# Second attention with fp16 projections, second mixture with its normalization over two turns

### What does this kernel compute?

```python
# second attention, x is a layer-normed h, B=16, N=1024, D=64, S=H=128
norm = jnp.linalg.norm(x, axis=-1, keepdims=True) * jax.lax.rsqrt(jnp.float32(d))
xn = x / jnp.maximum(norm, EPS) * g
uv = jax.nn.silu(jnp.einsum('bnd,de->bne', xn, W_uv) + b_uv)
u, v, base = uv[..., :H], uv[..., H:2 * H], uv[..., 2 * H:]
q = base * gamma[0] + beta[0]
k = base * gamma[1] + beta[1]
qk = jnp.einsum('bns,bms->bnm', q, k) * jax.lax.rsqrt(jnp.float32(S))
attn = jnp.square(jax.nn.relu(qk))
gated = u * jnp.einsum('bnm,bmh->bnh', attn, v)
out = jnp.einsum('bnh,hd->bnd', gated, W_o) + b_o
# second mixture: each batch goes to two experts, with one pair of weights per batch
h = jax.nn.gelu(jnp.einsum('nd,edf->enf', xf, W1) + b1[:, None, :], approximate=False)
y = jnp.einsum('enf,efd->end', h, W2) + b2[:, None, :]
out = jnp.einsum('ne,end->nd', w_dense, y).reshape(B, S, D)
out = _layer_norm(out + x, gamma, beta)
```

### Which lines change?

Second attention: the weights are loaded twice, into partitions 0 to 63 and 64 to 127, scaled by WS = 64 and split into an fp16 high and an fp16 low part. xn is copied beside itself, so that the transposes give it on both halves of the partitions; ScalarE writes all of it as fp16, and VectorE replaces the lower half by what the rounding left. Projections become fp16 matmuls over 128 rows. The biases of base and u go into the activations, the bias of v comes from a third matmul of ones with a 128-row matrix in which two rows are not zero. The operands move from turns 1 to 4 to turns 2 to 5, the output projection from turn 5 to 1, its addition and the mean from turn 6 to 1, the split of q and k is shared between turns 4 and 5, and the variance moves to turn 6. Second mixture: the part of the normalization from the variance on is done one body later, with one more body at the end and a new signal `z_free`.

```diff
@@ attention1_weights
-    w.uv = w.tensor("wuv", [D + 1, 3 * S1], (lambda t: t[0:D, :], wuv), (lambda t: t[D:D + 1, :], buv.unsqueeze(0)))
+    w.uv = w.tensor("wuv", [P, 3 * S1], (lambda t: t[UPPER, :], wuv), (lambda t: t[LOWER, :], wuv))
+    w.bu = w.tensor("buv_u", [P, 1], (whole, buv[0:S1].unsqueeze(1)))
+    w.bb = w.tensor("buv_base", [P, 1], (whole, buv[2 * S1:3 * S1].unsqueeze(1)))
...
@@ emit_attention1, gpsimd
+                    nc.gpsimd.tensor_copy(xn[:, :, D:2 * D], x).then_inc(xn_ready.sem, 1)
+                for at in ([b - 1] if has_prev else []) + ([b] if b is not None and not has_next else []):
+                    pool.wait_ge(mean_done.sem, mean_done.take())
+                    nc.gpsimd.tensor_tensor(centred[:, :, :], batch(h_sb, at), wide(batch(mean, at), D),
+                                            ALU.subtract).then_inc(centred_done.sem, 1)
+                if has_next:
                     for i in range(2):
...
-                for at in ([b - 1] if has_prev else []) + ([b] if b is not None and not has_next else []):
...
@@ tensor
-                        last = nc.tensor.transpose(pps[0:D, t * P:(t + 1) * P], xn[:, t, :], ident[:, :])
+                        last = nc.tensor.transpose(pps[:, t * P:(t + 1) * P], xn[:, t, :], ident[:, :])
                 elif kind == "v":
                     for t in range(TILES):
-                        last = nc.tensor.matmul(pps[:, t * P:(t + 1) * P], xT[:, t * P:(t + 1) * P],
-                                                w_sb[:, S1:2 * S1], start=True, stop=True)
+                        for n, (left, right) in enumerate(((xs[:, t * P:(t + 1) * P], uvh[:, S1:2 * S1]),
+                                                           (xs[:, t * P:(t + 1) * P], uvl[:, S1:2 * S1]),
+                                                           (ones[:, :], bv2[:, :]))):
+                            last = nc.tensor.matmul(pps[:, t * P:(t + 1) * P], left, right, start=(n == 0),
+                                                    stop=(n == 2))
                 else:
                     col = 0 if kind == "u" else 2 * S1
                     for j in range(2):
-                        last = nc.tensor.matmul(pps[:, j * HALF:(j + 1) * HALF], w_sb[:, col:col + S1],
-                                                xT[:, j * HALF:(j + 1) * HALF], start=True, stop=True)
+                        cols = slice(j * HALF, (j + 1) * HALF)
+                        first = nc.tensor.matmul(pps[:, cols], uvh[:, col:col + S1], xs[:, cols], start=True, stop=False)
+                        last = nc.tensor.matmul(pps[:, cols], uvl[:, col:col + S1], xs[:, cols], start=False, stop=True)
...
-                    if has_next and 1 <= m <= 4:
-                        operand(("xT", "base", "u", "v")[m - 1])
-                    if m == 5 and has_prev:
+                    if m == 1 and has_prev:
                         project()
+                    if has_next and 2 <= m <= 5:
+                        operand(("xT", "base", "u", "v")[m - 2])
@@ vector
-                    if m == 4 and has_next:
-                        dve.wait_ge(base_done.sem, base_done.take())
-                        for i in range(2):
-                            nc.vector.tensor_scalar(full[i][:, :], base[:, :], gb[:, i:i + 1], gb[:, i + 2:i + 3],
-                                                    ALU.mult, ALU.add)
-                            nc.vector.tensor_scalar(high[i][1 - par][:, :], base[:, :], gb[:, i:i + 1],
-                                                    gb[:, i + 2:i + 3], ALU.mult, ALU.add).then_inc(split.sem, 1)
-                    if m == 6 and has_prev:
+                    if m == 1 and has_prev:
                         add_projection(b - 1)
                         measure_mean(b - 1)
-                if has_prev:
-                    measure_variance(b - 1)
+                    if m == 2 and has_next:
+                        dve.wait_ge(xs_high.sem, xs_high.take())
+                        nc.vector.tensor_tensor(xs[LOWER, :], pps[LOWER, :], xs[LOWER, :],
+                                                ALU.subtract).then_inc(p_free.sem, 1)
+                    if m in (4, 5) and has_next:
+                        i = m - 4
+                        if i == 0:
+                            dve.wait_ge(base_done.sem, base_done.take())
+                        nc.vector.tensor_scalar(full[i][:, :], base[:, :], gb[:, i:i + 1], gb[:, i + 2:i + 3],
+                                                ALU.mult, ALU.add)
+                        nc.vector.tensor_scalar(high[i][1 - par][:, :], base[:, :], gb[:, i:i + 1],
+                                                gb[:, i + 2:i + 3], ALU.mult, ALU.add).then_inc(split.sem, 1)
+                    if m == 6 and has_prev:
+                        measure_variance(b - 1)
@@ scalar
+                    if m == 4 and has_prev:
+                        square()
...
-                            nc.scalar.activation(xT[0:D, :], pps[0:D, :], ACT.Copy).then_inc(p_free.sem, 1)
...
+                            nc.scalar.activation(xs[:, :], pps[:, :], ACT.Copy).then_inc(xs_high.sem, 1)
...
@@ emit_experts, gpsimd
+                if prev2:
+                    pool.wait_ge(var_ready.sem, var_ready.take())
+                    nc.gpsimd.tensor_tensor(rstd[:, :], zv[par][:, :], half[:, :], ALU.pow).then_inc(rstd_ready.sem, 1)
                 if ahead:
                     gather(par, i + 2)
-                if prev:
-                    pool.wait_ge(var_ready.sem, var_ready.take())
-                    nc.gpsimd.tensor_tensor(rstd[:, :], zv[nxt][:, :], half[:, :], ALU.pow).then_inc(rstd_ready.sem, 1)
-                    pool.wait_ge(z_ready.sem, z_ready.take())
-                    nc.gpsimd.tensor_tensor(batch(h_sb, i - 1), batch(h_sb, i - 1), z[nxt][:, :, :],
-                                            ALU.add).then_inc(h_ready.sem, 1)
                 if next:
                     pool.wait_ge(b2_ready.sem, b2_ready.take())
                     nc.gpsimd.tensor_tensor(base[nxt][:, :, :], batch(y_all, i + 1), shared(b2s[nxt][:, :], TILES),
                                             ALU.add).then_inc(base_ready.sem, 1)
+                if prev2:
+                    pool.wait_ge(z_ready.sem, z_ready.take())
+                    nc.gpsimd.tensor_tensor(batch(h_sb, i - 2), batch(h_sb, i - 2), z[par][:, :, :],
+                                            ALU.add).then_inc(h_ready.sem, 1)
+                    pool.drain().then_inc(z_free.sem, 1)
@@ vector
+                if prev2:
+                    dve.wait_ge(squared.sem, squared.take())
+                    link(nc.vector.reduce_sum(zv[par][:, :], sq[:, :, :], AX.X))
+                    nc.vector.tensor_scalar(zv[par][:, :], zv[par][:, :], 1.0 / D, EPS, ALU.mult,
+                                            ALU.add).then_inc(var_ready.sem, 1)
                 if prev:
                     zb, mb = z[nxt][:, :, :], zm[:, :]
+                    dve.wait_ge(z_free.sem, z_free.take())
...
-                if prev:
-                    dve.wait_ge(squared.sem, squared.take())
-                    link(nc.vector.reduce_sum(zv[nxt][:, :], sq[:, :, :], AX.X))
-                    nc.vector.tensor_scalar(zv[nxt][:, :], zv[nxt][:, :], 1.0 / D, EPS, ALU.mult,
-                                            ALU.add).then_inc(var_ready.sem, 1)
+                if prev2:
+                    zb = z[par][:, :, :]
                     link(nc.vector.tensor_tensor(zb, zb, shared(weights.gamma[:, :], TILES), ALU.mult))
                     dve.wait_ge(rstd_ready.sem, rstd_ready.take())
```

More of the change, by code:

```diff
@@ L126, in attention1_weights @@
     w = Weights(ctx, nc, "a1")
-    w.uv = w.tensor("wuv", [D + 1, 3 * S1], (lambda t: t[0:D, :], wuv), (lambda t: t[D:D + 1, :], buv.unsqueeze(0)))
+    w.uv = w.tensor("wuv", [P, 3 * S1], (lambda t: t[UPPER, :], wuv), (lambda t: t[LOWER, :], wuv))
+    w.bu = w.tensor("buv_u", [P, 1], (whole, buv[0:S1].unsqueeze(1)))
+    w.bb = w.tensor("buv_base", [P, 1], (whole, buv[2 * S1:3 * S1].unsqueeze(1)))
+    v_row = buv[S1:2 * S1].unsqueeze(0)
+    w.bv = w.tensor("buv_v", [P, S1], (lambda t: t[0:1, :], v_row), (lambda t: t[32:33, :], v_row))
     w.gb = w.tensor("gb", [P, 4], (lambda t: t[:, 0:2], gam), (lambda t: t[:, 2:4], bet))
@@ L1295, in emit_attention1 @@
         w_sb, gb, wo_sb, bo_sb = w.uv, w.gb, w.wo, w.bo
-        xn = sb("xn1", [P, TILES, D])
-        xT = sb("xT1", [D + 1, T])
+        xn = sb("xn1", [P, TILES, 2 * D])
+        xs = sb("a1_xs", [P, T], F16)
+        uvh = sb("wuv_h", [P, 3 * S1], F16)
+        uvl = sb("wuv_l", [P, 3 * S1], F16)
+        bv2 = sb("bv_hl", [P, S1], F16)
+        ones = sb("ones1", [P, P], F16)
         base = sb("base", [P, T])
@@ L1312, in emit_attention1 @@
         scaled = s("scaled1")
+        xs_high = s("xs_high1")
         xn_ready = s("xn_ready1")
@@ L1349, in body @@
                     pool.wait_ge(xn_free.sem, xn_free.take())
```

(79 more changed lines are left out.)

### Where does the old version spend its time?

How to read it: one execution, slowest core, us unless ns; L and a number is a source line. 1 busy time by engine, 2 the same in 40 slices (tenths; PEclk the granted TensorE clock), 3 DMA queues, 4 the chain that set the end, 5 groups by cost and what they waited for, 6 DMA issues and landing times. The chain is left out here.

```text
span 3007.9 us, 49452 instructions
## 1 busy us (share of the span) xinstructions
PE 2669.9 (89%) x18838; PEld 1056.3 (35%) x18838; DVE 2121.7 (71%) x2984; ACT 1962.6 (65%) x2875; POOL 1165.0 (39%) x1062
## 2 busy tenths in 40 slices
PE   6883999999999999999999589999979999999375
PEld 4441232322233232223332234444434445544221
DVE  3444989999998999899899755555544555555577
ACT  2233999999999999999999445655553344333253
POOL 5552443333244333323432244544532222221366
PEclk9995999999999999999999789999998999999697
DMA  7651211111111111111111022121210000000011
GB/s 200 176 162 29 50 44 34 49 42 40 37 49 46 32 47 42 42 34 49 49 32 40 1 65 78 57 85 57 71 43 1 0 0 0 0 0 0 11 53 49
DMA packets 87005, 142.49 MB, mean 47 GB/s; under 512 B 28257, under 2 KB 30498, under 8 KB 86946
## 3 DMA queue, kind: packets, MB, share of 16 engines
q1 hardware_dynamic: 75170, 99.74, 12.4%
q0 software_dynamic: 11776, 41.97, 4.8%
HBM read 78.19 MB, written 4.72 MB: 28 GB/s over the span
## 5 line engine op out<-in xcount | busy, mean ns | idle before, releaser
L750 DVE TENSOR_REDUCE nmax<-ring 128x1 f32<-128x1024 f32 x1024 | 1191.3, 1210 | 125.4 <-PE ring L676 122.5
L798 ACT ACTIVATE exps<-ring,nmax 128x1024 f32<-128x1024 f32 x1024 | 1141.0, 1115 | 112.1 <-DVE nmax L750 110.6
L676 PE MATMUL ring<-k_stack,q_stack 96*128 96x512 f16 x2048 | 624.5, 387 | 57.5 <-ACT exps L798 28.1
L690 PE MATMUL outT<-exps,vz 128*32 128x256 f32 x8192 | 640.7, 391 | 0.9 <-DVE gated L762 0.5
L832 POOL TENSOR_TENSOR vz<-v,rz 128x128 f32<-128x128 f32 x257 | 102.8, 400 | 893.3 <-DVE rz L757 829.8
L1087 ACT ACTIVATE hid<-hps,b 128x1024 f32<-128x1024 f32 x256 | 285.1, 1114 | 199.1 <-PE hps L1028 197.8
L690 PEld LDWEIGHTS outT<-exps,vz 128*32 128x32 f32 x8192 | 169.1, 108 | 418.5 <-issue 392.7
L1483 DVE TENSOR_SCALAR a<-sps 128x1024 f32<-128x1024 f32 x128 | 156.2, 1220 | 212.7 <-PE sps L1384 210.4
L1517 ACT ACTIVATE a<-a 128x1024 f32<-128x1024 f32 x128 | 135.3, 1057 | 254.8 <-DVE a L1483 254.8
L676 PEld LDWEIGHTS ring<-k_stack,q_stack 96*128 96x128 f16 x2048 | 122.7, 98 | 469.6 <-ACT exps L798 329.7
L1038 PE MATMUL yps<-hid,w 128*64 128x512 f32 x1024 | 267.0, 600 | 1.2 <-ACT hid L1087 1.2
(11 more groups left out here) (247 smaller groups left out, 3539.5 us busy)
## 6 DMA issues: line engine op xcount, KB each, us to landing
wb<-m_spread SPq DMA_DIRECT2D x256, 128.0 KB, 3.0
q_stack<-split_hi SPq DMA_DIRECT2D x256, 64.0 KB, 2.0
k_stack<-split_hi SPq DMA_DIRECT2D x256, 64.0 KB, 2.0
q_stack<-split_lo SPq DMA_DIRECT2D x128, 64.0 KB, 2.0
k_stack<-split_lo SPq DMA_DIRECT2D x128, 64.0 KB, 2.0
out_h<-h SPq DMA_DIRECT2D x16, 256.0 KB
win<-in_table,idx POOLq DMA_INDIRECT x128, 3.9
n_stack<-split_hi SPq DMA_DIRECT2D x16, 128.0 KB, 2.2
```

Of the source, the lines that this page charges most:

```text
L676: last = nc.tensor.matmul(tile[:, j * HALF:(j + 1) * HALF], q_st[e.group][:, e.head, e.tile * P:(e.tile + 1) * P], k_st[e.group][:, e.head ...
L690: last = nc.tensor.matmul(outT[h * DH:(h + 1) * DH, quarter], vz[:, e.n % EG, h * DH:(h + 1) * DH], e_sb[:, e.n % EG, h, quarter], start=f ...
L750: nc.vector.tensor_reduce(nmax[:, e.head:e.head + 1], ring[e.slot][:, :], axis=AX.X, op=ALU.max, negate=True).then_inc(max_done.sem, 1)
L798: nc.scalar.activation(e_sb[:, k, e.head, :], tile[:, :], ACT.Exp, bias=nmax[:, e.head:e.head + 1], scale=1.0, accum_out=zsum[:, k, e.head ...
```

### How fast was the old version?

| | us |
|---|---|
| time, median of three runs | 3011.26 |
| the profiled execution's own time | 3009.74 |
| its span in the trace | 3007.9 |
| PE busy | 2669.9 (89%) |
| VectorE (DVE) busy | 2121.7 (71%) |
| ScalarE (ACT) busy | 1962.6 (65%) |
| GpSimd (POOL) busy | 1165.0 (39%) |

### What did the forecast say?

The prediction took the attention stage to be bound by PE, its matmuls end to end. It summed 3011 - 23 (attention) - 12 (second mixture) = 2976 us, between 2955 and 2994, with chance 0.92 of faster.

### Did it help?

| | before | after |
|---|---|---|
| time, us (median) | 3011.87 | 2966.36 (2964.21 to 2966.69) |
| the profiled execution's own time | 3009.74 | 2966.41 |
| its span in the trace | 3007.9 | 2964.6 |
| second attention, from its first xn to the first row of the routing | 558.0 | 523.0 |
| second mixture, from its first index copy to the end | 162.6 | 151.0 |

The account below looks back on a forecast made before the run.

Parts of the forecast that it names:

- The projections' saving: Second attention: fp16 matmuls save about 1.7 us a batch for base and u; 2.2 with v, about 33 over 15.
- The waits of TensorE: Second attention: VectorE's added work in turns 1 and 2 brings new PE waits, 0.6 us a batch, 9 us in all.
- the setup: Setup of the changed kernel: adds 1 us.
- The mixture: Second mixture: root wait leaves VectorE's path; 8.2 us a turn gives 14 us over 15 turns, extra turn costs 2: minus 12.
- The strongest way to a slower kernel: Attention and second mixture: v at weight-load pace, 3 us; PE stalled 2 us a batch; turns 9.3 us: 3020 us; slower, chance 0.04.

### Why the prediction held, and where a term of its sum was off

**The main cause.** The kernel became 45 us faster chiefly because TensorE, the engine that bounds the second attention, has less to do there: with the fp16 projections alone, in the old order, the kernel took 2980.0 us against 3010.8, and a batch 30.91 us in place of 33.07. Those 2.16 us are what the instructions save from start to start: base and u 0.85 us each (1.72 to 0.88 and 0.86), v 0.45 (1.79 to 1.34). The second cause is the mixture part, 11.6 us of its stage (alone 2999.3 us against 3010.8). The new order of the attention adds little on top: 2975.9 us with order and fp16 projections, 4 us less than with the projections alone.

**The projections' saving: held, with one misreading.** The prediction gave 2.2 us a batch. For base and u it went by start-to-start times (0.84 us each). For v it took the length of the row, 1.95 us, where the next group starts 1.79 us after v's first instruction, so it forecast 0.55 us for v, and 0.45 came. The 24 short matmuls of v, estimated at 1.4 us, took 1.34 us, 56 ns each, with a new weight load in front of every one, and the 512-column ones took 0.215 us. At the granted clock of 1.00, the 2.4 GHz level, that is as the Trainium skill, "TensorE: Matmul & The Clock Gate", section "Wait — 56ns, not 53.3ns?", has it: 55.6 and 215.7 ns from start to start.

**The waits of TensorE: the step that failed.** The prediction allowed 0.6 us of *new* waits a batch, 9 us in all, and took nothing off for the old ones (8.7 us over 15 batches in the view of waits). The new wait was foreseen right in place and size. (A body of the loop handles one batch, in eight turns.) VectorE adds the projection and takes the mean in turn 1, ahead of the relu of turn 2; so ScalarE squares late, copies the fp16 operand late, and VectorE subtracts late. The timeline of the changed kernel shows this chain:

```profile
2406.97 0.69 DVE L1493 TENSOR_REDUCE stats<-h  x1 [0.18 <-issue]
...
2407.78 1.22 DVE L1505 TENSOR_SCALAR a<-sps 128x1024 f32<-128x1024 f32 x1
...
2409.03 1.06 ACT L1548 ACTIVATE a<-a 128x1024 f32<-128x1024 f32 x1 [5.22 <-DVE a L1505]
...
2409.99 1.00 ACT L1555 ACTIVATE a_xs<-pps 128x1024 f16<-128x1024 f32 x1
...
2411.03 1.23 DVE L1514 TENSOR_TENSOR a_xs<-pps,a_xs 64x1024 f16<-64x1024 f32 x1 [2.03 <-ACT a_xs L1555]
2412.29 1.23 DVE L1505 TENSOR_SCALAR a<-sps 128x1024 f32<-128x1024 f32 x1
```

The transposes had ended at about 2408.9 us; base starts only at 2412.31, and the relu of turn 3 at 2412.29. With the subtraction left out of the attention part (the operand's lower half then repeats the high part, and the result is wrong) a batch took 30.09 us in place of 30.73, so the subtraction at this place costs 0.65 us a batch; in the old order it cost nothing that shows, as a batch there fell by all that the instructions save. The trace of the changed kernel splits the 0.65 us by start times: base starts 0.36 us late for the subtraction, and the next value matmuls, which need the relu that stands behind it, another 0.17 us late, their second instruction 0.1 more. That adding the projection and taking the mean are what makes the subtraction late is read from the rows above; no run moved them alone.

What the prediction missed is that the same new order takes away old waits: with the order alone a batch took 32.26 us in place of 33.07, 0.8 less. The timeline of the kernel before shows the larger of them:

```profile
2503.76 0.69 DVE L1477 TENSOR_REDUCE stats<-a_centred 128x512 f32 x1 [1.75 <-ACT a_centred L1531]
2504.79 1.22 DVE L1483 TENSOR_SCALAR a<-sps 128x1024 f32<-128x1024 f32 x1 [0.35 <-issue]
...
2506.04 0.38 PE L1384 MATMUL sps<-a_qh,a_kl 128*128 128x512 f16 x1
...
2507.25 1.95 PE L1395 MATMUL ops<-a,v 128*128 128x512 f32 x4 [0.82 <-ACT a L1517]
```

The variance stood on VectorE at the end of a body, waiting for ScalarE, right ahead of the first relu of the next body. The value matmuls that need this relu's scores started 1.21 us after the matmul ahead of them in place of 0.22, so 1.0 us late, and 0.55 us late in the next batch. Those behind the old place of the added projection and the mean came 0.20 us late in every batch. With the order alone, which moves all three, the trace has one such group, 0.23 us late. The run changed several places at once, so the share of each is read from the trace and not isolated.

So waits fell by about 0.2 us a batch where a growth of 0.6 was forecast, and the attention gave 35.0 us where 23 was forecast; these 12 us are why the kernel came out 10 us below the forecast. From the runs of each part alone, 33.07 - 2.16 - 0.81 makes 30.10 us a batch without the subtraction's cost, and 30.09 was measured. No run shows the 1 us that the prediction gave to the setup: the start of the attention scatters by more.

**The view of waits misled.** It named 8.7 us for 15 batches, 0.6 a batch, but the order alone won back 0.8. It counts a wait from the modelled end of the matmul ahead, and these lengths overlap: the value matmuls above were 1.0 us late and are listed with 0.82, and those that came 0.20 us late are in no row of it. Start-to-start times show both.

**The mixture: the total held by luck, as its terms missed.** The prediction gave 14 us for 15 turns of 8.2 us in place of 9.1, took back 2 us for the extra body, and came to minus 12. Measured with that part alone: 14.7 us between the first and the last residual add, 3.5 back for the extra body, and 0.5 less at the end, minus 11.6. But a full turn takes 8.6 to 8.7 us, not 8.2; the last three turns, in which GpSimd gathers nothing, fell from 25.0 to 16.7 us together and made up for it. VectorE's wait for the reciprocal root went from 25.9 to 1.6 us; the wait for `z_free` that was forecast came to only 3.6 us. What holds the full turn is a collision and then GpSimd. Adding beta, the last step of the normalization on VectorE, took 1.9 to 2.1 us beside GpSimd's base add, which prepares the next batch, and 0.69 us once that add was moved behind the residual add; then the stage was 4.9 us shorter, and GpSimd had no wait for data left in its 8.4 us turn. The Trainium skill, "SBUF — State Buffer", section "Who interferes with whom", says that a VectorE instruction with two SBUF inputs contends with a GpSimd instruction that reads SBUF, and that the order of issue decides which of them blocks. The trace agrees on the contention. On the order it does not: in all eleven such turns of the changed kernel the beta add began 0.07 to 0.22 us ahead of the base add, and still it was the one held up and ended 0.56 us after it, while the base add kept its 1.28 us. Times on GpSimd are rough in a profile, so these starts alone do not settle who was issued first.

**The strongest way to a slower kernel** was that the short matmuls go at the pace of weight loads (3 us for v), that the wait for the copy stalls TensorE by 2 us a batch, and that waiting for `z_free` holds the mixture's turns at 9.3 us. The first did not happen (1.34 us), the second only to 0.65 us, and the turns took 8.6 to 8.7 us. The 3020 us given for it is too low by its own terms: 0.65 us saved and 2 us lost a batch, 1 us of setup, and 5 us lost in the mixture make about 3037 us.

**The stages ahead.** The trace of the changed kernel starts the second attention 3.2 us later. The added weight loads were suspected. No run bears the suspicion out: with the loads the attention part alone started it 1.9 us earlier than before, and with the order alone, which loads nothing more, it started 5.5 us later. Over all eight traces the start is at 2254.4 us in the mean of the four with the loads, and at 2254.4 in the mean of the four without.

### What carries over to other kernels?

In a stage where TensorE's matmuls stand end to end, price a change of the arithmetic by start-to-start times, not by the lengths of rows: the instructions saved 2.15 us a batch by their starts, and the batch became 2.16 us shorter. A reordering has two signs: count the waits that the old order has at the seams of the loop body before adding those that the new one makes, and look for small ones in start times and in the period of the loop, not only in the list of waits. Where VectorE and GpSimd share a loop, taking a wait away lets them run beside each other, so look at which of their operations will then meet.

### What did the runs show of the hardware?

- A VectorE operation of 8 elements a partition (`zv`, 0.17 to 0.20 us in the kernel before) took 0.88 us beside GpSimd's residual add, and up to 1.53 us when it began 0.2 us ahead of that add. Both times it ended within 0.05 us of the add's end. In that stretch of 1.53 us the add itself, 1.28 us, was not longer.
- With the base add moved to the end, GpSimd's indirect DMA instruction took 1.55 to 1.58 us in the ten turns where VectorE's multiplication by gamma had begun 0.03 to 0.06 us ahead of it, and 1.04 us in the one where that multiplication began 0.02 us behind. Mostly it took 0.94 to 1.09 us, but in the kernel before also 1.26 us in every second turn, without that neighbour, and once 1.31 us in the changed kernel, where that multiplication had begun 0.19 us ahead. So something can hold its issue up; what does was not isolated.
- Draining GpSimd's queue to release one signal left 0.8 us in which it began nothing else.
- In both kernels with the old order the period of the attention alternated between two values (33.29 and 32.85 us with fp32 projections, 31.13 and 30.69 us with fp16 ones), and in none with the new order. The difference lies in how late the value matmuls behind the variance were (1.0 and 0.55 us with fp32 projections): in every second batch VectorE stood idle for 0.35 us ahead of the relu there. The kernel's loop holds two batches a pass, but that this idle time comes from the turn of the loop is not shown.
